# Filling the score operands of the first layer in two blocks: keys first, then queries

**Trace summary.** The page is one execution under the profiler, slowest core; times in us unless marked ns, Lnnn a source line. Parts: engine busy times, 40 slices in busy tenths (PEclk is TensorE's granted clock), DMA queues, the critical chain, the costliest instruction groups (busy, mean ns, idle before and its releaser), DMA issues. The chain is left out here.

```text
span 3720.9 us, 100897 instructions
## 1 busy us (share of the span) xinstructions
PE 3535.7 (95%) x27136; PEld 3170.1 (85%) x27136; DVE 2906.2 (78%) x10168; ACT 2393.7 (64%) x7736; POOL 1903.5 (51%) x2700
## 2 busy tenths in 40 slices
PE   7999999979999999996999999999996999999998
PEld 6888888868999999995888888888985899999997
DVE  5888888886777777775788888888885777777777
ACT  5878787876888888884223232322323888888887
POOL 2222222225666666663444454445543666666665
PEclk9999999999999999998999999999998999999999
DMA  5556655555555555544010110111002555555553
GB/s 152 134 133 143 140 138 134 137 132 131 129 128 130 126 132 125 133 117 115 19 39 30 34 34 24 34 35 34 27 26 68 129 127 129 129 128 130 126 133 94
DMA packets 193937, 375.97 MB, mean 101 GB/s; under 512 B 25521, under 2 KB 132273, under 8 KB 193713
## 3 DMA queue, kind: packets, MB, share of 16 engines
q1 hardware_dynamic: 193712, 373.79, 41.3%
HBM read 96.87 MB, written 50.33 MB: 40 GB/s over the span
## 5 line engine op out<-in xcount | busy, mean ns | idle before, releaser
L1230 DVE CUSTOM_DVE_ANT_0 L_shifted<-scores,L_edge 128x256 f32<-128x256 f32 x2304 | 872.8, 420 | 425.4 <-PE scores L799 301.3
L1038 ACT ACTIVATE L_probs<-L_shifted,L_negmax 128x256 f32<-128x256 f32 x2304 | 1151.3, 508 | 48.7 <-DVE L_negmax L1230 48.3
L671 POOL TENSOR_TENSOR L_fold<-L_shifted 128x256 f32<-128x256 f32 x768 | 573.8, 747 | 457.7 <-DVE L_negmax L1230 423.3
L822 PE MATMUL probsT<-ident,L_probs 128*128 128x128 f32 x4608 | 697.1, 273 | 7.7 <-ACT L_pT L1053 3.5
L702 POOL TENSOR_TENSOR L_hp<-L_hp,L_rows 128x384 f32<-128x384 f32 x384 | 408.5, 1071 | 438.3 <-ACT L_hp L1089 437.5
L1053 ACT ACTIVATE L_pT<-probsT 128x512 f32<-128x512 f32 x960 | 569.0, 593 | 67.6 <-PE probsT L822 67.6
L822 PEld LDWEIGHTS probsT<-ident,L_probs 128*128 128x128 f32 x4608 | 534.4, 141 | 17.1 <-issue 9.2
L799 PE MATMUL scores<-L_kq_stack 96*128 96x256 f32 x2304 | 503.3, 300 | 11.0 <-DVE L_negmax L1230 6.1
L734 PE MATMUL proj<-L_w_hi,L_xT_odd 128*128 128x384 f32 x1728 | 490.3, 349 | 1.0 <-ACT L_hp L1089 0.8
L734 PE MATMUL proj<-L_w_hi,L_xT 128*128 128x384 f32 x1728 | 487.8, 348 | 0.6 <-DVE L_v L1202 0.4
L1089 ACT ACTIVATE L_hp<-proj 128x384 f32<-128x384 f32 x384 | 188.7, 492 | 457.4 <-PE proj L734 457.3
(11 more groups left out here) (114 smaller groups left out, 7241.7 us busy)
## 6 DMA issues: line engine op xcount, KB each, us to landing
L_kq_stack<-L_kq_parts SPq DMA_DIRECT2D x1152, 192.0 KB, 4.0
x_after<-y SPq DMA_DIRECT2D x96, 384.0 KB, 4.2
x_tiles<-x_after SPq DMA_DIRECT2D x96, 384.0 KB, 3.2
adj_tiles<-adj SPq DMA_DIRECT2D x128, 256.0 KB, 3.4
x_tiles<-x SPq DMA_DIRECT2D x32, 384.0 KB, 3.2
out<-y SPq DMA_DIRECT2D x32, 384.0 KB, 4.2
stage<-L_gnn_Wk SPq DMA_DIRECT2D x3, 576.0 KB, 8.5
stage<-L_gnn_Wq SPq DMA_DIRECT2D x3, 576.0 KB, 6.6
```

What stands on the lines that cost most here:

```text
L671: g_.tensor_tensor(L.fold[:], L.shifted[:, h % NSH, :, 0:N // 2], L.shifted[:, h % NSH, :, N // 2:N], ALU.add).then_inc(fold_half.h, 1)
L822: mm = t_.transpose(pt_ps[h % 2][:, N * kt + P * q:N * kt + P * q + P], L.probs[:, h % NPB, q, P * kt:P * kt + P], ident[:])
L1038: ins = a_.activation(L.probs[:, s % NPB, q, :], L.shifted[:, s % NSH, q, :], ACT.Exp, scale=-1.0, bias=L.negmax[:, H * b + s, q:q + 1], a ...
L1230: ins = v_.tensor_tensor_reduce(L.shifted[:, h % NSH, q, :], sc_ps[h % 2][:, N * q:N * q + N], L.edge[:, QT * (n % GP) + q, :], 1.0, FMAX, ...
```

**Timings so far.**

| what | value |
|---|---|
| median of 3 runs | 3725.17 us (3723.41 to 3725.26) |
| profiled execution | 3722.65 us, span 3720.9 us |
| TensorE busy, share of span | 3535.7 us, 95% |
| VectorE / ScalarE / GpSimd busy | 78% / 64% / 51% |
| mean granted clock of TensorE | 0.986 |
| stretch 100 to 800 us (first layer, 28 graphs): TensorE idle until the low part L1184 | 26.2 us, 28 times, longest 1.3 |
| the same stretch: ScalarE idle until the stack's transfers | 79.5 us, 28 times, longest 3.2 |

**Computes.**

```
q = split_heads(x @ Wq + bq);  k = split_heads(x @ Wk + bk);  v = split_heads(x @ Wv + bv)
scores = q @ k.T / sqrt(32) + beta * adj;  scores = where(adj > 0, scores, -9e15)
x = layernorm(x + softmax(scores) @ v)
```

**Modification.** In the first layer (`L.proj` false; its number is 0) the twelve transfers become twenty-four of half the size (96 KB): twelve with the keys' parts, issued when the third key chunk is written (`proj_free` at 3), and twelve with the queries' parts, issued when the third query chunk is written (`proj_free` at 6). Each transfer counts 16 on `stacked[j]` as before, so a unit counts 96 there in place of 48, and both waiters wait for six transfers per group. Layers 1 and 3 keep one block of twelve.

```diff
+KQ, KEY, QUERY = slice(0, 2), 0, 1
+STACKS = {False: ((KC, ((0, KEY, 0), (1, KEY, 0), (2, KEY, 1))), (2 * KC, ((0, QUERY, 2), (1, QUERY, 3), (2, QUERY, 2)))),
+          True: ((2 * KC, ((0, KQ, slice(0, 3, 2)), (1, KQ, slice(0, 4, 3)), (2, KQ, slice(1, 3)))),)}
...
-                    s.per = 16 * 3
+                    s.per = 16 * 3 * len(STACKS[L.proj])
...
-                        wait_apart(sp, proj_free, proj_free.at(g, V_USE))
-                        for j in range(J):
-
-                            for r, (first, step) in enumerate(((0, 2), (0, 3), (1, 1))):
-                                sp.dma_start(L.kq_stack[HD * r:HD * r + HD, nb, j, :, :, :].bitcast(F32),
-                                             L.kq_parts[HD * j:HD * j + HD, first:first + step + 1:step, :, :]
-                                             .bitcast(F32)).then_inc(stacked[j].h, 16)
+                        for done, moves in STACKS[L.proj]:
+                            wait_apart(sp, proj_free, proj_free.at(g, done))
+                            for j in range(J):
+
+                                for r, kq, part in moves:
+                                    sp.dma_start(L.kq_stack[HD * r:HD * r + HD, nb, j, kq, :, :].bitcast(F32),
+                                                 L.kq_parts[HD * j:HD * j + HD, part, :, :].bitcast(F32)
+                                                 ).then_inc(stacked[j].h, 16)
...
-                        pe.wait_ge(stacked[j].h, stacked[j].at(g, 16 * 3))
+                        pe.wait_ge(stacked[j].h, stacked[j].at(g, 16 * 3 * len(STACKS[L.proj])))
```

**Predicted.** TensorE was taken to bound the first layer, stalled through ScalarE's wait for transfers. Per graph, 0.94 plus some 0.3 less a new 0.8 us wait gave 0.4 us, 13 us in all: 3712 us, range 3682 to 3742.

**Effect.** Run time went down by 1.4%.

| | before | after |
|---|---|---|
| median | 3724.29 us (4 runs) | 3673.94 us (4 runs, 3671.52 to 3676.19) |
| ratio | 1 | 0.9864, 95% interval 0.9851 to 0.9877 |
| span of the profiled execution | 3720.9 us | 3672.7 us |

The kernel is 1.4% faster. The difference of the spans is 48.2 us, and 46.7 of it comes from the first layer: the next layer's first adj transfer is issued at 780.64 us, where it stood at 827.30.

What follows compares the result with a forecast made beforehand.

Steps and rivals of the forecast that it cites:

- the way the stall travels: First layer: the last transfer holds ScalarE 2.89 us; TensorE then loses 0.94 us for want of a free projection bank.
- an issue costs about 0.6 us even at half the size: First layer's stack: the queue spends about 0.60 us per transfer, hardly less at half size; twelve issues take 7.2 us.
- The prediction said 2.4: First layer's query block starts about 2.4 us later than the whole block did, pushed back by the key block's issues.
- TensorE meets a new wait of about 0.8 us: First score matmul, 5.9 us after the block's start, waits for the first three query transfers, landing at 6.7 us.
- 2.4 + 1.2 + 3.1 = 6.7 us: Landing of the first three query transfers, with the query block starting 2.4 us late; the first score stands at 5.9.
- a last landing at 12.5 us: Last query transfer, issued at 9.6, lands at about 12.5 us against 13.6 before; ScalarE's wait falls by 1.1 us.
- 0.94, with some 0.3: First layer's gain per graph: TensorE's 0.94 us projection-bank stall goes, plus some 0.3 us from evictions that come sooner.
- The other side: x and adj loads delay the key block, issues cost 0.7 us, first score waits 2.2: 3755 us; chance of slower 0.28.

**Why the prediction was wrong.**

**The main cause, outright.** What the change removes is one wait on a buffer that is reused: ScalarE may not write the next graph's first key chunk before the last transfer has read the old one. With that wait taken away by a second buffer for the keys, and every transfer as large and as late as in the kernel before, the kernel took 3666.31 us against 3724.76; the change took 3673.94. In the change the wait fell from 2.89 to about 0.5 us a graph, and a graph of the first layer from 24.7 to 22.9 us. It fell because the keys' half is issued ahead: with the same small transfers all issued after the third query chunk the kernel took 3868.75 us.

**Right: where the kernel is bound, and the way the stall travels.** The prediction said that TensorE bounds the layer, that the last transfer holds ScalarE, and that ScalarE's lateness reaches TensorE through a projection bank that comes free late. That is what the waits show before, and they are gone after.

**Right: an issue costs about 0.6 us even at half the size.** The median of the small transfers is 592 ns, and twenty-four of them occupy the queue for 15.2 us without a pause. The key block therefore does push the query block back, by about 2.1 us after the third query chunk is complete at 424.57 (419.10 plus twelve issues of 0.633 us is 426.7). The prediction said 2.4, but its own terms, 7.2 us for twelve issues less 5.1 between the chunks, give 2.1.

**Wrong, the step that failed: "TensorE meets a new wait of about 0.8 us" at the first score.** The prediction let the first three query transfers land at 2.4 + 1.2 + 3.1 = 6.7 us, when the first score stands at 5.9. The term measured nearly nothing: over 641 us of the layer the scores waited 0.9 us in all. The landing was mis-sized. The prediction took 3.1 us from the rows of the full-sized transfers; the small ones land in 2.2 us. The 2.4 was 0.3 too long as well. So the first three query transfers land about 2.1 + 1.3 + 2.2 = 5.6 us after the query chunk, and the first score comes at 5.9 us (430.51 - 424.57). The order of the danger was right but the margin falls on the other side: with the key block one chunk later that very wait appears, 1.4 us a graph, and the kernel takes 3728.75 us. The same mis-sizing hid how far ScalarE's wait would fall: 1.1 us was forecast from a last landing at 12.5 us, and it fell by 2.4, because the transfers were done 11.4 us after the query chunk (435.98 - 424.57).

**Wrong: the size of the gain, "0.94, with some 0.3".** The prediction counted 0.94 us a graph for the stall and some 0.3 for other work that comes sooner. The idle time before one matmul was read, where the stretch should have been: TensorE was busy 601.36 of 641 us, so 39.6 us were idle, 24.2 before the projection and 14.0 before the transpose that waits for the copy of `oT`. Both end with the stall; the second alone was 0.54 us a graph. A graph gained 24.64 - 22.88 = 1.76 us where 1.24 less 0.8 was forecast. Of this, 1.46 us is idle time that went; the other 0.30 us is shorter busy time of as many matmuls (23.13 to 22.83 us a graph), and its cause stays open. 1.76 us in 31 repetitions would be 55 us; the spans differ by 48.2, because the first graphs of the layer gain less: the fifth x load is issued only 2.4 us earlier (95.11 against 97.50). There, between 20 and 110 us, the scores wait 4.5 us for the transfers, 1.5 before.

**The other side did not come.** A loss, 3755 us, was named for the case that the loads of x and adj push the key block back and an issue costs 0.7 us, so that the score waits 2.2 us. Issues averaged 0.633 us, and the loads stood in the queue just before the key block with next to no delay: the last is issued by 418.91, the third key chunk is complete at 418.95, and the block begins 0.15 us after that.

**What to carry to other kernels.**

When a stall ends on a buffer that is reused, ask for both deadlines of the transfers that read it, the last landing (who overwrites the source) and the first (who needs the result), and work out each with the landing time of transfers of the new size. Splitting transfers costs queue time (here 15.2 us for twenty-four pieces where twelve of twice the size took 10.1), so it has to be paid for by what it lets start earlier: the same pieces issued late made the kernel 3.9% slower. And the price of a stall is read from the busy time of the binding engine over many repetitions, not from the idle time before the one instruction where it first shows.

**What the runs showed of the hardware that was not expected.**

The issue time of a stack transfer did not halve with its size, and the landing fell. The first three of 192 KB, into an idle queue, took 0.594 to 0.636 us to issue and 2.8 to 3.4 us to land; those of 96 KB took 0.592 us and 2.2 us (medians). Further back in their block the large ones took longer, with medians of 0.886 us and 4.0 us over all of them. Why is open. That the DMA engines were busy does not explain it alone: between 419.3 and 422.6 us in the changed kernel they were busy for 94% of the time, with the loads of x and adj among the transfers, and six small transfers were issued in 0.525 to 0.613 us each. The Trainium skill, page "DMA: Bandwidth & Descriptors", section "Rules for kernel authors", advises to coalesce many small transfers into one large one. The queue's time bears that out here (15.2 us for twenty-four pieces, 10.1 for twelve of twice the size, the same bytes). The kernel's time does not, since half of the smaller pieces could start earlier.

In the kernel that issues all the small transfers late, TensorE had a granted clock of 0.58 over the 3.5 us around and after the end of 4.00 us without a matmul, near the lower of its two levels (1.2 of 2.4 GHz), with 0.63 us for a pair of matmuls that takes 0.40 us at full clock; in the kernel before the change, whose stalls were 0.94 and 0.54 us, the clock stayed at 1.00. The Trainium skill, page "TensorE: Matmul & The Clock Gate", Part 1, says that idleness of the array lowers its clock to half; this trace agrees, with 0.58 after the idle 4.00 us. The slower matmuls made the late issue of the small transfers dearer than the wait by itself: 1.8 us of the 4.4 us that a graph lost.
